# A transformer block on eight cores: ready exponentials ahead of squares, and a reordered start

## What was changed

- ScalarE: the squares of a tile go ahead of a ready exponential only where the exponentials have reached that tile; before, the squares always went first.
- VectorE and GpSimd: the steps from bmax to cb get the first priority. The last subtraction in the ffn weights, and the residual loads, wait for the bound of tile 0.
- The last row of the QKV weights is loaded as one row, not 128 times; TensorE spreads it over 128 partitions by a product with ones, and ScalarE copies it to where the broadcast stood.
- The loads of bo and wo are issued before the rotation (1, 1), not before (0, 0).
- Ten warm-up products on the identity after the second QKV job of tile 0; the warm-up products of the end read the identity too, and no longer wo.
- plan(): other assumed times in the first 62 us, other weights of the wo and ffn jobs and a shorter look ahead, and full-height ("f") steps allowed in the first QKV jobs.

```diff
 MERGE = 500
-WARM = (4, 3, 34, 3)
+COLD = 48000
+WARM = (4, 3, 34, 3, 10)
 WEIGHTS = 11800
...

-    kn = dict(look=500, early=1, full=1, q=0.0, w=4.2, f=6.2)
+    kn = dict(look=300, early=1, full=1, q=0.0, w=5.2, f=7.2)
     kn.update(knobs or {})
...
                lambda g: (("qkv", g, 0), ("av", AVS_BEFORE[NT] - 1) if g >= KV_SLOTS else None)),
-        "bmax": ("DVE", 2, 340, 423, tiles, lambda g: (("nt" if g < PE_NORM else "nr2", g), old("bprod", g - 1))),
-        "krun": ("DVE", 2, 130, 232, tiles, lambda g: (("bmax", g),)),
-        "bprod": ("DVE", 2, 130, 208, tiles, lambda g: (("krun", g), old("bsq", g - 1))),
-        "cb": ("DVE", 2, 110, 150, tiles,
+        "bmax": ("DVE", -1, 340, 423, tiles, lambda g: (("nt" if g < PE_NORM else "nr2", g), old("bprod", g - 1))),
+        "krun": ("DVE", -1, 130, 232, tiles, lambda g: (("bmax", g),)),
+        "bprod": ("DVE", -1, 130, 208, tiles, lambda g: (("krun", g), old("bsq", g - 1))),
+        "cb": ("DVE", -1, 110, 150, tiles,
                lambda g: (("bsq", g), ("e", first[g - 1] - 1) if g >= 2 else None)),
...
         "sub": ("DVE", 0, 2200, 2300, [(nb,) for nb in range(3)], lambda nb: (("wqd", nb),)),
-        "fsub": ("DVE", 6, 1160, 1250, [(k,) for k in range(4)], lambda k: (("st1", 2, 1),)),
+        "fsub": ("DVE", 6, 1160, 1250, [(k,) for k in range(4)], lambda k: (("cb", 0),)),
         "ag1": ("DVE", 4, 130, 205, tiles, lambda g: (("st1", g, 1), old("xb", g - 2))),
...
         "r4": ("POOL", 0, 540, 570, tiles, lambda g: (("ep4", g), old("m4", g - 2), old("x2", g - 2))),
-        "bsq": ("POOL", 1, 530, 560, tiles, lambda g: (("bprod", g), old("cb", g - 1))),
+        "bsq": ("POOL", -1, 530, 560, tiles, lambda g: (("bprod", g), old("cb", g - 1))),
         "r1": ("POOL", 3, 540, 570, tiles, lambda g: (("ep1", g), old("xb", g - 2))),
...
                  lambda g: (("wqd", g - 2) if g < 5 else None, old("xb", g - X_BUFS))),
-        "xr": ("SP", 4, 420, 4000, tiles, lambda g: (("wqd", 2), old("x1", g - R_BUFS))),
+        "xr": ("SP", 4, 420, 4000, tiles, lambda g: (("cb", 0), old("x1", g - R_BUFS))),
     }
...
     for nb in range(3):
-        done["wqd", nb] = 21000.0 + 6000.0 * nb
+        done["wqd", nb] = 21000.0 + 8500.0 * nb
     done["x", 0] = 5000.0
-    done["x", 1] = 8000.0
+    done["x", 1] = 9500.0
     t = 0.0
...
                 n = nxt["sq"]
-                if n < NTILES and ready(t, *side["sq"][5](n)):
+                first_tile = e_next < n_units and n <= UNITS[e_next][0]
+                exp_now = e_next < s_next and ready(t, ("s", e_next), ("cb", UNITS[e_next][0]), *(("av", u) for u in e_readers(e_next)))
+                if n < NTILES and (first_tile or not exp_now) and ready(t, *side["sq"][5](n)):
                     order["ACT"].append(("sq", n))
...
                     occ, dur = 670, 760
+                if name in ("load", "xr") and t < 62000:
+                    dur = 9500
                 order[e].append((name,) + idx)
...
             late = [p for p in parked if p["need"] not in pick]
-            tail = a_next == n_avs and not parked and lane[64] is None and (lane[0] is None or not lane[0][64])
+            tail = (a_next == n_avs or pos["qkv"] <= 3) and not parked and lane[64] is None and (lane[0] is None or not lane[0][64])
             act = None
...

-                end = t + (PE_FULL if act == "f" else PE_MM)
+                end = t + (PE_FULL if act == "f" else PE_MM) * (2 if t < COLD else 1)
                 parts, ended = [], []
...
                         done[w["job"]] = end + 166 + SEEN
+                        if w["job"] == ("qkv", 0, 1):
+                            order["PE"].append(("warm", WARM[4]))
                     else:
...
         v_xc, v_kc, v_qc = sem("dve_xt"), sem("dve_kt"), sem("dve_qt")
+        p_wl, a_wl = sem("pe_wlast"), sem("act_wlast")
         p_cp, p_x1p, v_cc, v_x1c = sem("pe_ctx_turned"), sem("pe_x1_turned"), sem("dve_ctxt"), sem("dve_x1t")
...
                             t.wait_ge(v_fl, 2)
+                    else:
+                        if unmet(a_wl, 3):
+                            t.wait_ge(a_wl, 3)

...
             t.wait_ge(s_g1, 16 * 2)
+            t.wait_ge(s_wl, 16 * 2)
+            t.wait_ge(v_set, 7)
+            for nb in range(3):
+                t.matmul(dn_ps[:, nb * 512:(nb + 1) * 512], bass.AP(vsb, 64, [[KV_SLOTS * 260, 1], [0, 128]]),
+                         ctxs[nb // 2][0:1, nb % 2 * 512:nb % 2 * 512 + 512], start=True, stop=True).then_inc(p_wl, 1)
             for part in range(2):
...
             t.wait_ge(v_set, 7)
+            pe_done = {"s": 0}
             for ev in order["PE"]:
...
                 elif name == "warm":
-                    if unmet(a_e, len(UNITS)):
-                        t.wait_ge(a_e, len(UNITS))
+                    if unmet(v_fl, 2):
+                        t.wait_ge(v_fl, 2)
+                    if pe_done["s"]:
+                        if unmet(a_e, len(UNITS)):
+                            t.wait_ge(a_e, len(UNITS))
                     for _ in range(ev[1]):
-                        t.matmul(s_ps[:, 0:512], eyeb[:], wo[:, 0:512], start=True, stop=True)
+                        t.matmul(s_ps[:, 0:512], eyeb[:], bass.AP(eyeb, 0, [[128, 128], [0, 4], [1, 128]]),
+                                 start=True, stop=True)
                 elif name == "nt":
...
                     mm.then_inc(p_s, 1)
+                    pe_done["s"] += 1
                 else:
...
                         v.wait_ge(s_wq[nb], 16 * 2)
-                    if unmet(s_wl, 16):
-                        v.wait_ge(s_wl, 16)
+                    if unmet(a_wl, 3):
+                        v.wait_ge(a_wl, 3)
                     for c, n, rows in ((0, 4, 128), (4, 3, 128), (7, 1, 127)):
...

+            for nb in range(3):
+                a.wait_ge(p_wl, nb + 1)
+                a.activation(out=ctxt[:, nb * 512:(nb + 1) * 512], in_=dn_ps[:, nb * 512:(nb + 1) * 512],
+                             func=AF.Copy).then_inc(a_wl, 1)
             for part in range(2):
...
             p.dma_start(out=g1b[:], in_=g1_d).then_inc(s_g1, 16)
-            p.dma_start(out=ctxt[:, 0:1536], in_=bass.AP(wlast_t, 0, [[0, 128], [1, 1536]])).then_inc(s_wl, 16)
+            p.dma_start(out=ctxs[0][0:1, 0:1024], in_=bass.AP(wlast_t, 0, [[1536, 1], [1, 1024]])).then_inc(s_wl, 16)
+            p.dma_start(out=ctxs[1][0:1, 0:512], in_=bass.AP(wlast_t, 1024, [[1536, 1], [1, 512]])).then_inc(s_wl, 16)
             for nb in range(3):
...
                 name, g = ev[0], ev[1]
-                if ev == ("rotp", 0, 0):
+                if ev == ("rotp", 1, 1):
                     p.dma_start(out=bob[:], in_=bass.AP(bo_t, 0, [[0, 128], [1, 1024]])).then_inc(s_bo, 16)
...
                 elif what == "xr":
-                    if unmet(s_wq[2], 16 * 2):
-                        s.wait_ge(s_wq[2], 16 * 2)
+                    if g == 0:
+                        if unmet(v_cb, 1):
+                            s.wait_ge(v_cb, 1)
                     if g >= R_BUFS:
...
                             s.wait_ge(v_x1, g - R_BUFS + 1)

```

## The computation

```python
x = x + _layernorm(attn(_layernorm(x)))      # 16 x 2048 x 1024
x = x + _layernorm(ffn(_layernorm(x)))

def attn(x):   # 16 heads of 64 for q, 4 for k and v
    q, k, v = x @ Wq + bq, x @ Wk + bk, x @ Wv + bv
    q, k = rotary(q), rotary(k)
    scores = where(causal, q @ k.T / sqrt(64), -inf)
    return softmax(scores) @ v @ Wo + bo

def ffn(x):    # the 512x512 W_real and W_imag are unfolded from G1_R, G2_R and G1_I, G2_I
    out_real = x_real @ W_real.T - x_imag @ W_imag.T + bias_real
    out_imag = x_real @ W_imag.T + x_imag @ W_real.T + bias_imag
```

## Baseline

| | |
|---|---|
| median of 3 runs | 833.89 us (832.08 to 834.46) |
| the profiled execution: time, span of its slowest core | 835.77 us, 834.2 us |
| spans of the eight cores | 824.5 to 834.2 us |
| granted TensorE clock of the cores | 0.968 to 0.987 |
| busy: TensorE, VectorE, ScalarE, GpSimd | 758.1, 590.8, 621.6, 507.2 us |
| loads, us from issue to landing | x 5.0, QKV weights 21.6, wo 23.6 |
| chain that ended last, by engine | TensorE 58%, issue 9%, VectorE 9%, DMA 9%, GpSimd 8%, ScalarE 4% |

### Its profile

How to read it: one execution, slowest core, us unless ns; L and a number is a source line. 1 busy time by engine, 2 the same in 40 slices (tenths; PEclk the granted TensorE clock), 3 DMA queues, 4 the chain that set the end, 5 groups by cost and what they waited for, 6 DMA issues and landing times.

```text
span 834.2 us, 27243 instructions; the slowest of 8 cores (824.5 to 834.2 us)
## 1 busy us (share of the span) xinstructions
PE 758.1 (91%) x9173; PEld 413.5 (50%) x9173; DVE 590.8 (71%) x1352; ACT 621.6 (75%) x683; POOL 507.2 (61%) x752
## 2 busy tenths in 40 slices
PE   2388998999998999999999999989999999998994
PEld 2134454555554555554555655545555555554541
DVE  6687698777667778658677998866776576774643
ACT  2005565998887999989896666879999999998910
POOL 5379597874467665556558689765754545453422
PEclk9788899999999999999999999999999999999987
DMA  8973667755444545336436577553443333242201
GB/s 163 203 160 69 139 128 161 139 137 115 113 91 91 131 105 119 94 83 134 120 105 109 130 164 142 153 104 80 107 105 79 92 82 94 65 115 78 65 27 50
DMA packets 155782, 92.64 MB, mean 111 GB/s; under 512 B 138432, under 2 KB 141664, under 8 KB 155648
## 3 DMA queue, kind: packets, MB, share of 16 engines
q1 hardware_dynamic: 150912, 84.70, 43.5%
q0 software_dynamic: 4736, 6.21, 4.9%
HBM read 46.11 MB, written 16.78 MB: 75 GB/s over the span
## 4 chain that ended last, share of the span: by engine, by line
PE 58%; issue 9%; DVE 9%; DMA 9%; POOL 8%; ACT 4%; SPq 2%; DVEq 0%; POOLq 0%; ACTq 0%
PE dn_ps L774 32%; PE dn_ps L903 12%; PE s_ps L881 12%; DMA xf<-x 5%; ACT e_s L1269 3%; POOL rot L1343 3%; DMA wqkv_s<-wqkv 2%; DVE st L947 2%; DVE x1f L1145 1%; POOL e_s L1351 1%; DVE pb L1054 1%; DMA ctxt<-ctxs 1%; POOL xb L1316 1%; PE dn_ps L864 1%; DVE pa L1052 1%
## 5 line engine op out<-in xcount | busy, mean ns | idle before, releaser
L1269 ACT ACTIVATE e_s<-s_ps,cbias 128x1024 bf16<-128x1024 f32 x544 | 566.3, 1117 | 107.4 <-PE s_ps L881 105.7
L774 PE MATMUL dn_ps<-wqkv_s,xt_s 64*128 64x512 bf16 (+1 forms) x1427 | 305.5, 385 | 16.6 <-DVE wqkv_s L963 13.4
L774 PE MATMUL dn_ps<-wo_s,ctxt 64*128 64x512 bf16 (+1 forms) x910 | 228.6, 382 | 2.0 <-DMA ctxt<-ctxs 0.7
L881 PE MATMUL s_ps<-qt_s,kt_s 64*128 64x512 bf16 x1088 | 211.2, 384 | 7.0 <-ACT e_s L1269 4.9
L774 PE MATMUL dn_ps<-wffn_s,x1t 64*128 64x512 bf16 (+1 forms) x960 | 211.0, 386 | 1.0 <-DVE x1f L1117 0.4
L903 PEld LDWEIGHTS dn_ps<-v_s,e_s 128*128 128x128 bf16 x4180 | 146.8, 98 | 82.9 <-issue 80.7
L903 PE MATMUL dn_ps<-v_s,e_s 128*128 128x65 bf16 x4180 | 171.8, 195 | 14.2 <-DVE pb L1054 3.9
L774 PEld LDWEIGHTS dn_ps<-wqkv_s,xt_s 64*128 64x128 bf16 (+1 forms) x1427 | 109.8, 96 | 87.7 <-issue 29.6
L1343 POOL TENSOR_TENSOR rot<-pa,pb 128x256 bf16<-128x256 f32 (+1 forms) x96 | 73.2, 763 | 74.2 <-DVE pb L1054 73.7
L1351 POOL TENSOR_SCALAR_AFFINE_SELECT e_s<-e_s 128x512 bf16<-128x512 bf16 x128 | 85.0, 688 | 49.3 <-ACT e_s L1269 49.3
L881 PEld LDWEIGHTS s_ps<-qt_s,kt_s 64*128 64x128 bf16 x1088 | 60.6, 93 | 89.9 <-issue 70.2
(11 more groups left out here) (97 smaller groups left out, 764.8 us busy)
## 6 DMA issues: line engine op xcount, KB each, us to landing
xf<-x SPq DMA_DIRECT2D x32, 512.0 KB, 5.0
xr<-x SPq DMA_DIRECT2D x32, 512.0 KB, 4.2
y<-x1f SPq DMA_DIRECT2D x31, 512.0 KB, 3.1
wqkv_s<-wqkv POOLq DMA_DIRECT2D x6, 512.0 KB, 21.6
wo_s<-wo POOLq DMA_DIRECT2D x2, 1024.0 KB, 23.6
bob<-bo POOLq DMA_DIRECT2D x1, 512.0 KB, 12.2
y<-x1f SPq DMA_DIRECT2D x2, 256.0 KB, 2.1
ctxt<-ctxs SPq DMA_TRANSPOSE x31, 3.4
```

The source lines that it names most:

```text
L774: mm = t.matmul(f32_of(job), src, w[rows, m * width + nb * 512:m * width + (nb + 1) * 512], start=start, stop=stop, tile_position=(at, 0))
L881: mm = t.matmul(ps[:, o + 512 * b:o + 512 * b + 512], ktv[rows, H, kv_slot(g, blk)], qt[g % QT_BUFS][rows, 4 * H * 128:(4 * H + 4) * 128], ...
L1269: a.activation(out=bass.AP(esb, ea, [[E_WIDTH, 128], [eb - ea, 2], [1, 512]]), in_=bass.AP(ps, o, [[2048, 128], [512, 2], [1, 512]]), func ...
```

## Timing with the edit

Change in run time: +1.4%.

The changed kernel took 845.12 us (median of 4 runs, 844.47 to 847.0), the kernel before 833.43 us. The ratio is 1.0145, with a 95% interval from 1.0122 to 1.0167: slower by 12 us, where 7 us faster was forecast.

A forecast was written before the change was run, and what follows sets the result against it. The prediction took TensorE to bound the kernel once under way and full DMA engines to limit the start; 2 + 2.5 + 1.5 + 1 made 7 us, so 834 less 7 is 827 us, range 819 to 835.

The forecast's parts named there:

- the later loads of residual, bo and wo: At the start: these loads start later, so the x load should land 2 to 3 us sooner; counted as 2.5 us.
- The way to the other side: wo, loaded about one tile later, holds up first output products, and dense jobs' new order adds waits: 838 us; slower 0.11.
- The last weight row: At the start: one row replaces a 0.39 MB broadcast load, saving 2 us of DMA ahead of the weights.
- The clock: Between 30 and 50 us: ten warm-up products may hold TensorE's clock, giving back up to 3 us; counted as 1.5.
- The bound ahead of the masks: On GpSimd: the softmax bound goes ahead of the masks, which stand on the chain with 1.23 us; counted as 1.
- The rule of ScalarE and the new weights: Steady part: exponentials ahead of squares touch 3.5 us of waits; scheduler weights may move a few us either way; counted 0.

## Review

### Why the prediction was wrong

**Main cause.** The loads of bo and wo, issued 30 us later, put 2.6 MB into the DMA engines just when the transposes of x tiles 3 and 4 were due. These took 14.5 and 12.5 us where x transposes in that part had taken 3.2 to 4.5 us; TensorE waited 12.1 us for them and was busy 24.7 in place of 34.2 us between 60 and 100 us. With these loads alone put back the changed kernel took 834.24 in place of 845.12 us (0.9963 in place of 1.0145 of the kernel before), and with them alone moved the kernel before rose to 1.0182. By the ratios that is 1.8% both ways, by the medians 10.9 us of the 11.7 us that were lost: the loads make up the slowdown, nearly or wholly.

**The step that failed.** The prediction took the DMA engines to be the limit of the start, which was so, and counted the later loads of residual, bo and wo as a pure gain, of 2 to 3 us for an x load. It put no cost on the place where the 2.6 MB would go instead. The x load of tile 4 did take less, 4.2 us, against 8.8 with the bo and wo loads put back. But the statistics that read it began at 48.2 us, against 48.7 with the loads put back, as VectorE came to them hardly sooner: the late loads gained 0.5 us there. The kernel before began them at 55.5 us because it issued this x load at 47.4 us; the changed kernel issues it at 40.1 us, and at 39.8 with the loads put back, so that gain is not the late loads'. Nor could the gain go on, as SyncE issued the transpose of tile 3 first, at 56.8 us (56.5 before): it held it for TensorE, which was not yet through with the tile whose buffer it takes. And there the moved load was waiting. The Trainium skill, page "DMA: Bandwidth & Descriptors", section "Queues, rings and completion order", says that each DMA engine takes turns, packet by packet, between the queues that have work. The trace agrees as far as it shows: from 60 to 80 us the packets of the load's queue took a share of 71.4% and those of SyncE's queue, with the transposes, 37.2%, and a transpose of x took about four times as long. That the turns are by packet is not shown by it. With half of wo late the longest transpose took 6.1 us and the ratio was 1.0037: fewer bytes beside the transposes cost less.

**The way to the other side.** The prediction named the late wo load as the strongest risk, but for another reason, that the output products would wait for wo, and put it, together with new waits later in the run, at 838 us. In the trace no product waited for wo: it landed at 83.7 us, the first product with it ran at 93.5. The load hurt as a neighbour, not as an input, and by more than was allowed for.

**The last weight row, counted as 2 us.** The queue of GpSimd's loads moved 5.82 in place of 6.21 MB, the 0.39 MB of the sum. It did not bring the weights in sooner where it matters: the first subtraction began at 23.0 us and had begun at 21.7, the third ended at 44.1 us and had ended at 42.8. TensorE's wait for the subtractions fell from 13.4 to 7.4 us. About 1 us of this is the warm-up products that stand in the wait: with the loads early it was 7.6 us with them and 8.7 without.

**The clock, counted as 1.5 us.** With the loads early the granted clock of the slowest core from 40 to 60 us was 0.90 with the ten warm-up products and 0.81 without, but in either case two of the eight cores had 1.00 there. So the products tend to hold the clock. The time did not settle what that is worth (0.9963 and 0.9989 of the kernel before, with overlapping intervals). The "up to 3 us" of the prediction is 3.5 by its own figures, 3.84 times 0.36 plus 6.52 times 0.32.

**The bound ahead of the masks, counted as 1 us.** No run isolates it.

**The rule of ScalarE and the new weights, counted as 0.** The rule alone gave 0.9959 of the kernel before (0.9942 to 0.9977), some 3 us that the prediction left out. But the kernel before itself moved by 0.5% between two sets of runs, and in the other set two kernels with the rule gave 1.0000 and 0.9989, so this gain is not certain. The new weights of the wo and ffn jobs move work: with the loads early, the old weights left 37.1 us behind the last exponential and the new ones 45.1, with the last exponential 6.8 us earlier. They were worth no time that these runs can tell for certain (1.0000 with the old weights, 0.9963 with the new ones, intervals that overlap).

**What is left of the forecast gain.** With the loads early, all of the rest of the change gives 0.9963, no more than the rule of ScalarE gives alone in the same set (0.9959). So the reordered start shows no net gain of its own. With the loads early TensorE is busy 68.3 us in the first 100 (64.3 before), of which some 2 us are warm-up products (66.2 without them). But it is idle 8.7 us from 100 to 200 us, where it was idle 4.4. That the start's gain is spent there is read from the two traces and not shown by a run; none takes the start's parts one by one.

### What to carry to other kernels

A load that is moved out of a crowded stretch lands in another. Before moving it, add its time from issue to landing (here some 25 us) to its new start, and look at which short, waited-for transfers fall into that span; they pay, even if nothing waits for the load itself. A smaller late load cost less here (half of wo late: 1.0037 in place of 1.0145), and a transfer that used to end just before the first transpose, as here at 56.1 us against 56.5, was in a good place.

### What was not expected of the hardware

A DMA transpose of one x tile, 3.2 to 4.5 us with the engines otherwise lightly used, took 12.5 to 18.9 us beside 2.6 MB of converting loads. With 1.05 MB in place of 2.6 MB it took 6.1 us at most.
